# Causal attention with a relative bias: the mask written into the staged products by GpSimd in place of mask products on TensorE

**Profile.** How to read it: one execution, slowest core, us unless ns; L and a number is a source line. 1 busy time by engine, 2 the same in 40 slices (tenths; PEclk the granted TensorE clock), 3 DMA queues, 4 the chain that set the end, 5 groups by cost and what they waited for, 6 DMA issues and landing times. The chain is left out here.

```text
span 1202.0 us, 21977 instructions
## 1 busy us (share of the span) xinstructions
PE 1050.5 (87%) x6945; PEld 658.6 (55%) x6979; DVE 659.1 (55%) x1993; ACT 636.5 (53%) x1275; POOL 200.0 (17%) x466
## 2 busy tenths in 40 slices
PE   7999999999978698999999991648999999987487
PEld 5555555655545498999999981213333333325254
DVE  4427888888856611211111104857666666775697
ACT  2447877877633232333333321526777777763697
POOL 0000000000000122222222210012222222330222
PEclk9958999999999898999999995869999999998798
DMA  5087898888749336666666644443111111100001
GB/s 184 1 306 293 321 330 322 316 321 324 290 141 360 136 110 226 223 222 219 225 218 222 220 140 153 152 147 91 47 49 46 47 46 46 47 20 10 0 32 40
DMA packets 75342, 199.55 MB, mean 166 GB/s; under 512 B 7880, under 2 KB 40904, under 8 KB 69256
## 3 DMA queue, kind: packets, MB, share of 16 engines
q1 hardware_dynamic: 71528, 188.45, 46.1%
q0 software_dynamic: 3744, 10.23, 2.2%
HBM read 134.82 MB, written 63.83 MB: 165 GB/s over the span
## 5 line engine op out<-in xcount | busy, mean ns | idle before, releaser
L784 DVE CUSTOM_DVE_ANT_0 unused<-mpsS,mask_bias 128x512 bf16<-128x512 f32 x256 | 172.0, 691 | 83.3 <-PE mpsS L717 82.9
L1526 ACT ACTIVATE hT<-ph,w 128x128 f32<-128x128 f32 x312 | 89.2, 369 | 207.7 <-PE ph L1500 207.7
L811 ACT ACTIVATE mPT<-mpsB 128x512 f32<-128x512 f32 x256 | 152.7, 597 | 81.1 <-PE mpsB L724 67.1
L1500 PE MATMUL ph<-xT,w 128*128 128x128 f32 x1248 | 152.1, 282 | 7.5 <-DMA w<-in_w1p 7.1
L1500 PEld LDWEIGHTS ph<-xT,w 128*128 128x128 f32 x1248 | 147.3, 197 | 10.8 <-issue 10.5
L1545 DVE TENSOR_TENSOR xn<-py,b 128x256 f32<-128x256 f32 x39 | 16.6, 425 | 247.4 <-PE py L1510 247.4
L1510 PE MATMUL py<-w,hT 128*128 x624 | 141.2, 379 | 0.7 <-DVE xn L1545 0.7
L659 ACT ACTIVATE scores<-scores,nm 128x512 f32<-128x512 f32 (+3 forms) x256 | 125.6, 557 | 9.8 <-DVE nm L624 9.8
L1510 PEld LDWEIGHTS py<-w,hT 128*128 128x128 f32 x624 | 115.6, 190 | 15.2 <-issue 1.1
L717 PE MATMUL mpsS<-mqk 96*128 96x512 bf16 x256 | 101.2, 397 | 19.5 <-DMA mqk<-packed 15.7
L611 DVE CUSTOM_DVE_ANT_0 scores<-psS,bias 128x512 f32<-128x512 f32 (+3 forms) x176 | 77.8, 487 | 54.6 <-PE psS L552 38.2
(11 more groups left out here) (267 smaller groups left out, 1621.5 us busy)
## 6 DMA issues: line engine op xcount, KB each, us to landing
w<-in_w1p SPq DMA_DIRECT2D x39, 1028.0 KB, 5.8
rel<-stage SPq DMA_DIRECT2D x44, 640.0 KB, 4.6
bias<-rel SPq DMA_DIRECT2D x44, 640.0 KB, 7.1
x<-rel SPq DMA_DIRECT2D x20, 640.0 KB, 6.8
mqk<-packed SPq DMA_DIRECT2D x64, 192.0 KB
w<-in_w2p SPq DMA_DIRECT2D x8, 1024.0 KB, 12.7
rel<-x SPq DMA_DIRECT2D x10, 640.0 KB, 3.2
rel<-mask_bias SPq DMA_DIRECT2D x10, 640.0 KB, 5.0
```

The source lines that it names most:

```text
L784: nc.vector.tensor_tensor_reduce(out=unused[:, i, :], in0=psS[i % 2][:, :], in1=mask_bias[:, i, :], scale=1.0, scalar=-3.0e38, op0=ALU.add ...
L811: nc.scalar.activation(PT[r][:, j, :], psB[j % 2][:, :], ACT.Exp, scale=1.0 / 4).then_inc(s_exp, 1)
L1500: mm = nc.tensor.matmul(ph[half][:, q * P:(q + 1) * P], w1[i][:, dk * F + f * P:dk * F + (f + 1) * P], xT[i][:, dk, :], start=(dk == 0), s ...
L1526: g = nc.scalar.activation(hT[i][:, f, :], ph[half][:, q * P:(q + 1) * P], ACT.Gelu, bias=w1[i][:, DK * F + f:DK * F + f + 1])
```

**Starting point.**

- time, median of 3: 1202.81 us (1201.06 to 1209.94)
- profiled execution: time, span: 1203.75 us, 1202.0 us
- busy in the whole span: TensorE 1050.5 us (87%), VectorE 659.1, ScalarE 636.5, GpSimd 200.0
- mask products, L552: 256, first at 70.1 us, last at 337.4 us

**Task.**

```python
def _skew(QEr):                       # relative products, turned from "distance" to "key" order
    B, H, R, C = QEr.shape
    padded = jnp.pad(QEr, ((0, 0), (0, 0), (0, 0), (1, 0)))
    reshaped = padded.reshape(B, H, C + 1, R)
    return reshaped[:, :, 1:, :]
...
    QEr = jnp.einsum('bhsd,ld->bhsl', q, Er_s)
    Srel = _skew(QEr)
    QK = jnp.einsum('bhsd,bhtd->bhst', q, k)
    attn = (QK + Srel) / math.sqrt(dh)
    causal = jnp.tril(jnp.ones((S, S), dtype=bool))
    attn = jnp.where(causal[None, None], attn, -jnp.inf)
    attn = jax.nn.softmax(attn, axis=-1)
    out = jnp.einsum('bhst,bhtd->bhsd', attn, v)
```

**Change tried.** The staged rows become one element wider (REL_P is 1281), and the added element of every staging buffer is set once to -2^100. After ScalarE has copied a unit of relative products to the staging buffer, GpSimd overwrites the part of each tile's first 128 columns that the turned read doesn't use for that tile (element c of row p with c < 127 - p) with -2^100. The turned read of the tile before runs into just these elements where a key lies above the diagonal, so the bias that is read back carries the mask. The write to DRAM waits for GpSimd (s_cut) where it waited for ScalarE. The turned read's row pitch is 1280 elements, where it was 1279. TensorE's mask products (hide) are gone, and each score tile is a product that starts and stops by itself, with the signal to VectorE behind each head's own products. For two of three pairs GpSimd does both heads in one instruction of 2 x 128 columns, for the third one for each head. The spreading of the values is put between these, every second step.

```diff
--- before.py
+++ after.py
@@ -60,10 +60,11 @@
     packed = dram("packed", (PIECES, B, D, 2, S), BF16)
 
     REL_W = sum(w for unit in CAUSAL_UNITS for _, _, w in unit)
+    REL_P = REL_W + 1
 
     x_rows = dram("x_rows", (TOK, D), F32)
     pair_out = dram("pair_out", (TOPK * TOK + SLOT_TILES * P, D), F32)
-    rel = [dram(f"rel_{r}", (P, REL_W), F32) for r in range(ROUND)]
+    rel = [dram(f"rel_{r}", (P, REL_P), F32) for r in range(ROUND)]
 
     with top:
         def sem(name):
@@ -441,7 +442,7 @@
             last = NP + GROUP
             kf = xnT
             with ExitStack() as ctx:
-                stage = [sb(ctx, f"stage{r}", [P, 2, REL_W]) for r in range(2)]
+                stage = [sb(ctx, f"stage{r}", [P, 2, REL_P]) for r in range(2)]
                 bias = [sb(ctx, f"bias{r}", [P, 2, REL_W]) for r in range(2)]
                 spare = x[:, :, :].rearrange("p t d -> p (t d)")
                 bias.append(spare[:, 0:2 * REL_W].rearrange("p (a w) -> p a w", a=2))
@@ -449,15 +450,15 @@
                 PT = [sb(ctx, f"PT{r}", [P, 2, REL_W]) for r in range(4)]
                 mx = sb(ctx, "mx", [P, 3, 2, NI])
                 nm = sb(ctx, "nm", [P, 3, 2, NI])
-                vals = Values(ctx, "a", wkv_flat[:, REL_W:REL_W + S])
+                vals = Values(ctx, "a", wkv_flat[:, REL_W + 4:REL_W + 4 + S])
                 psE = ctx.enter_context(nc.psum_tensor("psE", [P, 2, 512], F32))
                 psS = ctx.enter_context(nc.psum_tensor("psS", [P, 2, 512], F32))
                 psT = ctx.enter_context(nc.psum_tensor("psT", [P, 2, 512], F32))
                 s_wr = [sem(f"s_wr{r}") for r in range(ROUND)]
                 s_rd = [sem(f"s_rd{r}") for r in range(ROUND)]
                 s_back = sem("s_back")
-                names = ("emm", "eev", "smm", "soft", "nm", "exp", "tmm", "tev", "seen", "seensp")
-                s_emm, s_eev, s_smm, s_soft, s_nm, s_exp, s_tmm, s_tev, s_seen, s_seen_sp = (
+                names = ("emm", "eev", "smm", "soft", "nm", "exp", "tmm", "tev", "seen", "seensp", "cut", "edge", "seenpool")
+                s_emm, s_eev, s_smm, s_soft, s_nm, s_exp, s_tmm, s_tev, s_seen, s_seen_sp, s_cut, s_edge, s_seen_pool = (
                     sem(f"s_{n}") for n in names)
                 block = ctx.enter_context(nc.Block())
 
@@ -467,7 +468,7 @@
                 def stage_of_head(p, h):
                     if p % STAGES < 2:
                         return stage[p % STAGES][:, h, :]
-                    return (spare[:, 2 * REL_W:3 * REL_W], wkv_flat[:, 0:REL_W])[h]
+                    return (spare[:, 2 * REL_W:2 * REL_W + REL_P], wkv_flat[:, 0:REL_P])[h]
 
                 def relative_bank(p, u):
                     return (psE, psS, psT)[u] if p < REL - SOFT else psE
@@ -499,11 +500,13 @@
                             sp.sem_inc(s_seen_sp, 1)
                             if p >= len(bias):
                                 sp.wait_ge(s_soft, piece(p - len(bias), NU - 1, h) + 1)
-                            skewed = bass.AP(rel[slot].ap().tensor, P - 1, [[REL_W - 1, P], [1, REL_W]])
+                            skewed = bass.AP(rel[slot].ap().tensor, P - 1, [[REL_P - 1, P], [1, REL_W]])
                             sp.dma_start(bias[p % len(bias)][:, h, :], skewed).then_inc(s_rd[slot], 16)
 
                     def write(p):
-                        sp.wait_ge(s_eev, NU * (p + 1))
+                        sp.wait_ge(s_cut, 4 * (p + 1))
+                        if p == 0:
+                            sp.wait_ge(s_edge, 4)
                         for h in range(2):
                             slot = (2 * p + h) % ROUND
                             wait(sp, s_rd[slot], 16 * (2 * p // ROUND))
@@ -542,15 +545,9 @@
                             pe.wait_ge(s_eev, NU * (REL - SOFT - 1) + 2)
                         for h in range(2):
                             wait(pe, s_soft, piece(p, u, h) - 1)
-                            for at, (i, off, w) in enumerate(units[u]):
-                                nc.tensor.matmul(psS[:, h, off:off + w], query(p, h, i), key(p, h, w),
-                                                 start=(at == 0), stop=False)
-
-                    def hide(p, u):
-                        for h in range(2):
-                            for at, (i, off, w) in enumerate(units[u]):
-                                mm = nc.tensor.matmul(psS[:, h, off + w - P:off + w], identb[:, :], dmask[:, :],
-                                                      start=False, stop=(at == len(units[u]) - 1))
+                            for i, off, w in units[u]:
+                                mm = nc.tensor.matmul(psS[:, h, off:off + w], query(p, h, i), key(p, h, w),
+                                                      start=True, stop=True)
                             mm.then_inc(s_smm, 1)
 
                     def turn_probs(p, u):
@@ -576,7 +573,6 @@
                                 relative(early, u)
                             if soft is not None:
                                 score(soft, u)
-                                hide(soft, u)
                             if late is not None:
                                 turn_probs(late, u)
                             if 0 <= g < NBH // GROUP and u < 2:
@@ -589,6 +585,10 @@
 
                 @block.vector
                 def _(dve):
+                    for i in range(2):
+                        nc.vector.memset(stage[i][:, :, REL_W:], NEG).then_inc(s_edge, 1)
+                    for h in range(2):
+                        nc.vector.memset(stage_of_head(2, h)[:, REL_W:], NEG).then_inc(s_edge, 1)
                     vals.clear(dve)
 
                     for n in range(-SOFT, last + 1):
@@ -626,9 +626,26 @@
 
                 @block.gpsimd
                 def _(pool):
-                    pool.wait_ge(vals.s_zero, 3)
-                    for g in range(NBH // GROUP):
-                        vals.spread_values(pool, g, g % 2)
+                    keep = dict(base=-(P - 1), channel_multiplier=1, compare_op=ALU.is_ge, fill=nc.gpsimd.to_reg(NEG))
+                    for n in range(-REL, NP):
+                        if n == 0:
+                            pool.wait_ge(vals.s_zero, 3)
+                        if n >= 0 and n % 2 == 0:
+                            vals.spread_values(pool, n // 2, n // 2 % 2)
+                        if (p := pair_at(n, REL)) is not None:
+                            for u, unit in enumerate(units):
+                                pool.wait_ge(s_eev, NU * p + u + 1)
+                                pool.sem_inc(s_seen_pool, 1)
+                                for i, off, w in unit:
+                                    cols = slice(512 * u + off, 512 * u + off + P)
+                                    if p % STAGES < 2:
+                                        first = stage[p % STAGES][:, :, cols]
+                                        cut = nc.gpsimd.affine_select(out=first, in_=first, pattern=[[0, 2], [1, P]], **keep)
+                                    else:
+                                        for h in range(2):
+                                            first = stage_of_head(p, h)[:, cols]
+                                            cut = nc.gpsimd.affine_select(out=first, in_=first, pattern=[[1, P]], **keep)
+                                    cut.then_inc(s_cut, 1)
 
                 @block.scalar
                 def _(act):
```

**Predicted.** The prediction took TensorE to set the pace in the causal stage, with VectorE and the DMA engines close behind. It summed 1202.8 - 15 (mask products) + 2 (start) + 4 (late bias reads) to about 1194 us, range 1180 to 1209 us.

**After the run.** The kernel needs nearly the same time, 0.42% less.

The kernel with the change takes 1198.7 us, median of 12 runs (1196.3 to 1204.86), beside 1205.72 us for the kernel before, median of 12 runs (1201.06 to 1209.94). The ratio is 0.9958, with a 95% interval of 0.9940 to 0.9977: about 5 us faster (0.0042 x 1205.7), clear of noise, and a little over half of the 8.8 us that was forecast. The two medians alone lie 7.0 us apart; the text goes by the ratio. The profiled execution took 1198.75 us, with a span of 1196.9 us.

A forecast was written before the change was run, and what follows sets the result against it.

The forecast's parts named there:

- TensorE as the pace-setter: Causal stage: TensorE, busy 58.47 of 60 us, sets the pace, so its saving of 0.48 us a pair counts, 15 us.
- The price of the products: TensorE's mask products: four held it 0.24 us, first and third unit an estimated 0.12 each; 0.48 us a pair.
- VectorE's earlier release: VectorE's first head of a unit starts earlier; 1.16 us idle shrinks, mattering only as far as TensorE waits; no gain counted.
- VectorE's floor of 7.0 us a pair: Causal stage: VectorE's limit on a pair, close behind TensorE, at about 7.0 us.
- GpSimd fits beside the loop: Selections between copy and write: at most 2.9 to 5.8 us a pair, fitting in 8 us; about 1 us later.
- The DMA engines give back part: Round trip through DRAM: DMA engines at 7.5 of a new 7.9 us a pair return part of the gain.
- 2 us for the start: Start of the causal stage: the first pair has no slack, so it gets 1 to 2 us longer.
- 4 us for late reads: Turned bias reads in the loop: late ones cost 4 us.
- The other side: Writes with 5124-byte rows or GpSimd's delay make the DMA round trip set the pace: about 1212 us; over 1% slower: 0.14.

**Why the prediction was wrong in its size and right in its direction.**

**Main cause.** The mask products held TensorE for 0.48 us a pair, but taking them away shortened an undisturbed pair by only 0.21 us, from 8.19 to 7.98. The rest became a longer wait in TensorE's own loop. The transposes of the third unit write the one psT bank pair, and must wait until VectorE has copied out those of the second. Between 130 and 310 us the idle time ahead of transposes put down to that copy rose from 13.4 to 30.3 us (weight loads and products together); the times of the products alone left 0.22 us of each pair idle before and 0.42 after. With the copies and the bias reads halved in both kernels a pair took 8.01 us with the masks on TensorE and 7.39 with the change, and the kernels stood 22.9 us apart (1195.22 against 1172.35 us); with both at full length it was 5 us (ratio 0.9958). Both reliefs were needed. With the reads alone halved the changed kernel's step stayed at 7.98 us. With the copies alone halved the two kernels stood 0.16% apart (1198.47 and 1197.37 us), since VectorE then waited 23 of 180 us for bias reads in the changed one: the round trip through DRAM is a second limit at nearly the same pace. A shorter copy also takes work off VectorE as a whole (busy 122.7 instead of 149.9 of 180 us with the masks); whether a second bank pair for psT would do as much was not run.

**TensorE as the pace-setter: half right.** The prediction read 58.47 busy of 60 us and let all of TensorE's saving through, 0.48 us a pair or 15 us. This is the step that failed. (It also took a pair as 8.38 us from a single one; the step is 8.19, which moves its floors by 0.1 to 0.2 us.) With the products left out and nothing put in their place the kernel took 0.9924 of the time before, 9.2 us less and not 15, and the step was 7.98 us there as well. The kernel before already had a wait for the copy in each pair, ahead of the third unit's transposes (0.22 us), and what was taken off TensorE ahead of it made it longer (0.44 us). Of TensorE's busy time the Trainium skill says (Trainium Kernel Development and Optimization, Performance Expectations) that it is a bad metric for how close a kernel is to its roofline, because matmuls are pipelined. The traces agree that it says little of the room left: with the masks and halved copies TensorE's rows filled 180.00 of 180 us at 8.01 us a pair, and the kernel with every mask product made twice, at 8.38, leaves its own work at most about 7.94 (an estimate from the 0.44 us that the further products took).

**The price of the products: right.** 0.48 us was estimated from four products that took 0.24 us and two guesses of 0.12. The rows of the kernel with the masks, with copies and reads halved, give 0.24, 0.12 and 0.12 us. The gap of 0.62 us a pair between the two relieved kernels is larger, and by the rows the part above 0.48 belongs to the next term.

**What the prediction saw and priced at nothing.** It said that VectorE's earlier release matters only as far as TensorE waits for VectorE afterwards. That was the right question with no number. TensorE waits for VectorE in two places. One is the copy out of psT: VectorE's floor of 7.0 us a pair was a sum of busy times, but its order is what counted, four score operations of the second unit (258.21 to 259.66), then the 1.22 us copy, then TensorE's next transposes at 260.87. The other is psS, which VectorE must have read before the next unit's scores are written. With copies and reads halved, TensorE took 1.43 us on average from a first unit's start to its mask products, and with the change 1.15 us from the same point to its transposes. No run changes that release alone.

**GpSimd fits beside the loop: right.** The selection of 256 columns takes 408 ns, below the 724 ns of the operation that stood as the bound; GpSimd was busy 16.11 of 60 us. With the wide rows and no masks, the kernel without the selections took 0.9954 of the time before and the one with them 0.9958. The start is later by 1.1 us (the first write at 61.64 instead of 60.53 us, VectorE's first score operation at 73.49 instead of 72.38), near the 1 to 2 us that were counted. It is made up for at once: the first nm, VectorE's small operation that ends a pair's scores, comes at 81.54 instead of 82.25 us.

**The DMA engines give back part: about right in sum.** Two terms, 2 us for the start and 4 us for late reads, were set against the gain. What the change lost against leaving the products out with the old rows was 0.34% of the time, about 4 us, with intervals that overlap by a little (0.9940 to 0.9977 against 0.9906 to 0.9942). With each read cut to its first half the change took 0.9908 instead of 0.9958, about 6 us less, at the same undisturbed step of 7.98 us. So the reads cost the changed kernel time at the start and in scattered long steps, not in the regular one. Not all of those long steps are the reads'. From the ninth pair on the changed kernel's profile has five of them, and their excess over the regular steps of the same place (7.82 or 8.13 us) comes to some 4.7 us. Two, of 9.40 and 9.31 us, fall where TensorE's granted clock was 0.86 of full speed (220 to 232 us) and 0.82 (319 to 328 us), between its levels of 1.2 and 2.4 GHz on average; they make 3.1 us of the 4.7, and the second is there with half reads too (9.30 us at 0.82). In those of 8.98 and 8.61 us, at a clock of 1.00, VectorE waited 0.76 and 0.45 us for a read; what held that of 8.48 the profile doesn't name. So late reads cost at most about 1.7 us between the ninth pair and the last of this one execution. Whether the change brings the stretches of lower clock is open: the kernel before has none from the ninth pair to 330 us, but with the masks kept and the copies halved there is one as well (a step of 9.66 us at 0.82).

**The other side: wider rows as the pace-setter.** It didn't come about. With the masks kept and only the rows widened the ratio was 0.9998 (0.9983 to 1.0013), although the DMA share rose from 0.88 to 0.93 and the writes landed after 5.9 instead of 4.9 us.

**What to carry to other kernels.**

An engine that is busy 97% of the time is not yet the one that sets the pace: ask in each step which wait it has left, and what it will wait for when its work gets shorter. Here a wait for another engine's copy, once in a step, grew from 0.22 to 0.44 us and with it swallowed more than half of a saving of 0.48 us. Full rows aren't proof either: one kernel's TensorE was busy 180.00 of 180 us and still waited inside its rows. Making the work in question twice gives an upper bound for what the engine really needs. To price such a limit, shorten the suspected copy in both kernels and compare the gaps, and expect a further limit behind it: it took relief of both VectorE's copy and the DMA round trip to see a gap of at least the 0.48 us. The pace of an undisturbed step, read from one operation that comes once in each, settled in single profiles what times known to 2 or 3 us could not. But look at the mean step beside it: in the changed kernel's profile the long steps took back what the regular ones had gained.

**What the runs showed of the hardware.**

With rows of 5124 instead of 5120 bytes in DRAM, and every row starting at another offset, the DMA engines' share rose from 0.88 to 0.93 at the same step of 8.19 us, and from 0.90 to 0.95 without the masks at 7.98 us. The writes landed after 5.9 instead of 4.9 us, the bias reads after 7.9 instead of 7.1. The Trainium skill describes how a descriptor that does not start on a 256-byte boundary is split into more transactions, with reads as its case (DMA: Bandwidth & Descriptors, How a descriptor splits into AXI transactions). The trace agrees in direction only; writes and reads changed alignment together here, and no run separates them.

GpSimd's in-place selection on fp32 took 408 ns for 128 x 256 and 292 ns for 128 x 128. VectorE's operations kept their length beside it: the scores' group 487 ns and the copies' 1044 ns on average, in both kernels.
